# Gathered rows, a first path on cells of 8 steps in four rounds filled by TensorE, and the coupling requested by ScalarE

**Trace summary.** The page is one execution under the profiler, slowest core; times in us unless marked ns, Lnnn a source line. Parts: engine busy times, 40 slices in busy tenths (PEclk is TensorE's granted clock), DMA queues, the critical chain, the costliest instruction groups (busy, mean ns, idle before and its releaser), DMA issues.

```text
span 110.2 us, 2002 instructions; the slowest of 8 cores (105.5 to 110.2 us)
## 1 busy us (share of the span) xinstructions
PE 79.9 (72%) x678; PEld 70.4 (64%) x678; DVE 91.7 (83%) x250; ACT 43.8 (40%) x119; POOL 4.7 (4%) x31
## 2 busy tenths in 40 slices
PE   6920999666098907764479999999999999922470
PEld 6910999544096705744369889899898999821220
DVE  0008976998969999999999999999999999999451
ACT  5005580685356335736487524062842100072000
POOL 8000800000000000000000000000000000000000
PEclk9997559999959999999999999999999999985555
DMA  0168400000000000000000000000000000000022
GB/s 6 77 170 293 144 1 0 6 3 0 0 0 0 0 3 6 0 3 0 0 0 6 0 0 0 0 6 0 0 0 3 0 6 0 0 0 0 0 94 97
DMA packets 2217, 2.55 MB, mean 23 GB/s; under 512 B 544, under 2 KB 1696, under 8 KB 2080
## 3 DMA queue, kind: packets, MB, share of 16 engines
q1 hardware_dynamic: 2208, 2.43, 6.7%
HBM read 1.91 MB, written 0.52 MB: 22 GB/s over the span
## 4 chain that ended last, share of the span: by engine, by line
DVE 42%; issue 7%; PE 3%; ACT 2%; DVEq 0%
DVE p_end L524 4%; DVE cubic L739 4%; DVE mean L524 3%; DVE force L524 3%; DVE point L524 2%; DVE change L802 2%; PE sums L484 2%; DVE path_w L660 1%; DVE y L828 1%; DVE miss L798 1%; DVE q_end L524 1%; DVE y L841 1%; DVE lean L524 1%; DVE mean L727 1%; DVE point L775 1%
## 5 line engine op out<-in xcount | busy, mean ns | idle before, releaser
L449 PEld LDWEIGHTS sums<-tanh_q,coup 128*128 128x128 f32 x256 | 29.6, 192 | 3.8 <-issue 2.9
L449 PE MATMUL sums<-tanh_q,coup 128*128 128x128 f32 x256 | 29.8, 275 | 0.7 <-ACT tanh_q L330 0.7
L411 PE MATMUL sums<-tanh_w,coup_half 128*128 128x64 f16 x144 | 6.1, 198 | 14.5 <-ACT tanh_w L295 14.5
L411 PEld LDWEIGHTS sums<-tanh_w,coup_half 128*128 128x128 f16 x144 | 5.3, 101 | 17.6 <-issue 17.4
L379 PE MATMUL unread<-ones 128*128 128x128 f32 x106 | 15.4, 307 | 1.1 <-POOL ones L502 1.1
L379 PEld LDWEIGHTS unread<-ones 128*128 128x128 f32 x106 | 15.0, 221 | 1.4 <-POOL ones L502 1.1
L295 ACT ACTIVATE tanh_w<-pair_w 128x128 f16<-128x128 f32 x18 | 4.6, 302 | 15.9 <-DVE pair_w L616 14.7
L388 PE MATMUL mixed<-x_t,weight 128*128 128x128 f32 x32 | 6.3, 385 | 5.0 <-DVE weight L543 5.0
L330 ACT ACTIVATE tanh_q<-point 128x512 f32<-128x512 f32 x6 | 3.8, 630 | 14.9 <-DVE point L524 9.9
L388 PEld LDWEIGHTS mixed<-x_t,weight 128*128 128x128 f32 x32 | 6.1, 298 | 5.2 <-issue 5.2
L528 DVE TENSOR_SCALAR place<-place 128x512 f32<-128x512 f32 x1 | 0.4, 427 | 8.5 <-DMA neuron<-neuron_of 8.5
(11 more groups left out here) (145 smaller groups left out, 141.9 us busy)
## 6 DMA issues: line engine op xcount, KB each, us to landing
coup<-coupling SPq DMA_DIRECT2D x1, 1024.0 KB, 9.7
x_t<-x SPq DMA_DIRECT2D x2, 256.0 KB, 8.9
out<-y SPq DMA_DIRECT2D x2, 256.0 KB, 2.0
place<-cond SPq DMA_DIRECT2D x1, 256.0 KB, 6.4
eye<-identity SPq DMA_DIRECT2D x1, 64.0 KB, 7.7
neuron<-neuron_of SPq DMA_DIRECT2D x1, 2.0 KB, 7.3
start<-cond_of SPq DMA_DIRECT2D x1, 2.0 KB, 6.0
bias_t<-bias SPq DMA_DIRECT2D x1, 2.0 KB, 7.6
```

The costliest lines, as they stand in the source:

```text
L411: m = t.matmul(into[:, c], coup_half[:, j, P * c:P * (c + 1)], tanh_w[:, j], start=False, stop=n == 0 and c == j == NC - 1)
L449: m = t.matmul(into[:, c], coup[:, j, P * c:P * (c + 1)], tanh_q[:, h, j], start=c == j == 0, stop=k == STAGES - 1 and c == j == NC - 1)
```

**Timings so far.**

| | before |
|---|---|
| time, median of 3 runs | 112.1 us (111.79 to 113.19) |
| span of the profiled execution, slowest core | 110.2 us |
| spans of the 8 cores | 105.5 to 110.2 us |
| TensorE matmul busy | 79.9 us (72%) |
| VectorE busy | 91.7 us (83%) |
| ScalarE busy | 43.8 us (40%) |
| first path, from first pair to last scans of it | 12.76 to 57.54 us |

**Task.**

```python
# x: (8, 256, 512) = batch, steps, neurons; cond: (8, 512)
ix = (cond + 1) * 0.5 * (512 - 1)              # interpolation along the neurons
x0 = floor(ix); w1 = ix - x0; w0 = 1 - w1
x = x + w0 * x[..., clip(x0)] + w1 * x[..., clip(x0 + 1)]      # "drive"
q = p = cond
for t in range(256):                            # classical RK4, DT = 0.01, then clip to +-20
    dq = q - q**3 / 3 - p + x[:, t] + tanh(q) @ coupling.T + bias
    dp = 0.08 * (q + 0.7 - 0.8 * p)
    q, p = rk4_step(q, p); trace[:, t] = q
return x + trace
```

**Patch.** The weight matrix goes; row numbers come from `cond`, and GpSimd gathers rows `x[row]` and `x` (one table row holds both) in four indirect DMAs. The first path is made for all 256 steps at once, on 32 cells of 8 steps, in four rounds; its first guess marches two spans of 128 steps. TensorE averages the drive over cells ahead of it and fills q and p between cell ends behind it. The coupling is loaded in two halves from ScalarE's queue. The sweep's tail gets one sum and one product (`bent`) more, and the bounds of the stopping rule are 4e-2 and 2e-2 where they were 1e-2 and 2.5e-3.

```diff
-W = 64
-GUESSES = 3
+L = 8
+K = T // L
+ROUNDS_ON_PATH = 4
+MARCH = 2
-SWEEP_BOUND = 1e-2
-ROUND_BOUND = 2.5e-3
+SWEEP_BOUND = 4e-2
+ROUND_BOUND = 2e-2
...
@@ sync
+            sp.dma_start(small_t[:], small).then_inc(small_loaded, 16)
+            for b, cs in sets:
+                sp.dma_start(x_t[:, cs], x[:, cs]).then_inc(x_loaded[b], 16)
             sp.dma_start(eye[:], identity).then_inc(eye_loaded, 16)
-            sp.dma_start(coup[:], coupling).then_inc(coup_loaded, 16)
...
@@ scalar
+            for b, cs in sets:
+                act.dma_start(coup[:, cs], coupling[:, cs]).then_inc(coup_loaded[b], 16)
...
+            for b, cs in sets:
+                act.wait_ge(x_loaded[b], 16)
+                for c in range(cs.start, cs.stop):
+                    for i in range(MARCH):
+                        span = slice(i * SPAN, (i + 1) * SPAN)
+                        a.activation(drive[:, c, span], x_t[:, c, span], ACT.Identity, bias=bias_t[:, c:c + 1],
+                                     accum_out=own_sum[:, c, i:i + 1]).then_inc(own_ready, 1)
...
+            a.activation(eighth_eye[:], eye[:], ACT.Copy, scale=1.0 / L).then_inc(eighth_ready, 1)
+            for j in range(L):
+                m = a.activation(lean_eye[j][:], eye[:], ACT.Copy, scale=2.0 * DT / L * (0.5 * (L - 1) - j))
...
+            for r in range(ROUNDS_ON_PATH):
+                act.wait_ge(pair_ready, r + 1)
+                a.activation(tanh_pair[:], pair[:, :, 1:], ACT.Tanh, scale=0.5).then_inc(tanh_pair_ready, 1)
+                a.activation(squared[:], pair[:, :, 1:], ACT.Square, scale=float(np.sqrt(STEP / 24.0))).then_inc(squared_ready, 1)
+                a.activation(half_growing[:], squared[:], ACT.Exp, scale=-3.0, bias=half_cell_step[:, 0:1]).then_inc(half_growing_ready, 1)
+                a.activation(growing[:, :, 1:], squared[:], ACT.Exp, scale=-6.0, bias=cell_step_size[:, 0:1]).then_inc(growing_ready, 1)
+                if r == 0:
+                    for b, cs in sets:
+                        coup_in_brief(b)
+                    act.wait_ge(cells_driven, NC)
+                    a.activation(twice_lean[:], of_lean, ACT.Copy).then_inc(lean_ready_w, 1)
+                    a.activation(by_half(less_sum), halves(of_drive), ACT.Copy, scale=-L * DT).then_inc(less_sum_ready, 1)
...
+            for h in range(NB):
+                act.wait_ge(p_fill_ready, h + 1)
+                a.activation(p[:, :, steps(h)], p_filled[h][:], ACT.Copy, scale=P_FELT).then_inc(p_set, 1)
...
@@ tensor
+            for c in range(NC - 1):
+                drive_of_cells(c)
...
+            for r in range(ROUNDS_ON_PATH):
+                into = sums_w[r % 2]
+                if r:
+                    t.matmul(into, eye[:], cell_drive[:], start=True, stop=False)
+                pe.wait_ge(tanh_pair_ready, r + 1)
                 for c in range(NC):
+                    for j in range(NC):
+                        t.matmul(into[:, c], coup_brief[:, j, P * c:P * (c + 1)], tanh_pair[:, j], start=r == c == j == 0, stop=False)
+                pe.wait_ge(p_sum_ready, r + 1)
+                t.matmul(into, p_eye[:], p_sum[:, :, :K], start=False, stop=False)
+                t.matmul(into, p_eye[:], p_sum[:, :, 1:], start=False, stop=True).then_inc(sums_w_ready, 1)
+                if r == 0:
+                    drive_of_cells(NC - 1)
+                    bridge(0, range(L - 1))
...
+            for h in range(NB):
+                shares(filled[h], part_eye, q_part[:, h], True).then_inc(fill_ready, 1)
+            fill_p(1)
...
@@ gpsimd
+            pool.wait_ge(row_ready, 1)
+            for c in range(NC):
+                g.indirect_dma_start(out=near_rows[:, c], out_offset=None, in_=table,
+                                     in_offset=bass.IndirectOffsetOnAxis(ap=row[:, c:c + 1], axis=0)).then_inc(gathered[c], 16)
...
@@ vector
+            for c in range(NC):
+                dve.wait_ge(gathered[c], 16)
+                axpy(drive[:, c], near_rows[:, c, :T], lower[:, c:c + 1], drive[:, c]).then_inc(drive_ready, 1)
+                axpy(drive[:, c], near_rows[:, c, T:], upper[:, c:c + 1], drive[:, c]).then_inc(drive_ready, 1)
+                v.tensor_scalar(drive_half[:, c], drive[:, c], -DRIVE_FAR, DRIVE_FAR, ALU.max, ALU.min).then_inc(drive_half_ready, 1)
+            for r in range(ROUNDS_ON_PATH):
+                if r:
+                    v.tensor_tensor(plain[:], path[:, :, :K], path[:, :, 1:], ALU.add).then_inc(plain_ready, 1)
+                    v.tensor_tensor(pair[:, :, 1:], plain[:], twice_lean[:], ALU.add).then_inc(pair_ready, 1)
+                    axpy(leaning[:], twice_lean[:], -0.5, plain[:]).then_inc(leaning_ready, 1)
+                    v.tensor_tensor_scan(flat(p_sum), flat(p_lasts), flat(pair), 0.0, ALU.mult, ALU.add).then_inc(p_sum_ready, 1)
+                    v.scalar_tensor_tensor(bend[:], squared[:], 2.0, leaning[:], ALU.mult, ALU.mult).then_inc(bend_ready, 1)
...
+                v.tensor_tensor(gain[:, :, 1:], half_growing[:], part[:], ALU.mult).then_inc(gain_ready, 1)
+                v.tensor_tensor_scan(flat(path), flat(growing), flat(gain), 0.0, ALU.mult, ALU.add).then_inc(path_made, 1)
...
+            v.tensor_scalar(path[:], path[:], -CLAMP, CLAMP, ALU.max, ALU.min).then_inc(clipped, 1)
+            v.tensor_tensor(by_half(q_part), halves(path[:, :, 1:]), halves(path[:, :, :K]), ALU.subtract).then_inc(q_part_ready, 1)
+            for h in range(NB):
+                v.tensor_tensor(in_cells(q, h), filled[h][:].rearrange("p c (k j) -> p c k j", j=L), held(path[:, :, ks].unsqueeze(3), NC, KB, L), ALU.add).then_inc(q_set, 1)
+            for part_of in ("force", "lean", "next force"):
+                ahead(part_of, steps(0), True)
...
@@ vector, the sweep's tail
-                v.tensor_tensor(seen[:], middle(change, CELL // 2 - 1), middle(change, CELL // 2), ALU.add).then_inc(seen_ready, 1)
+                v.tensor_reduce(seen[:], change[:, :, CELL // SAMPLES // 2:T:CELL // SAMPLES].rearrange("p c (k s) -> p c k s", s=SAMPLES), AX.X, ALU.add).then_inc(seen_ready, 1)
...
+                v.scalar_tensor_tensor(seen_more[:], seen[:], 0.25, seen[:], ALU.mult, ALU.mult).then_inc(squared_seen, 1)
+                v.tensor_tensor(bent[:], seen_more[:], middle(q, CELL // 2), ALU.mult).then_inc(bent_ready, 1)
```

More of the change, by code:

```diff
@@ L22 @@
 TB = T // NB
-W = 64
-WINDOWS = T // W
-GUESSES = 3
+L = 8
+K = T // L
+KB = K // NB
+ROUNDS_ON_PATH = 4
+MARCH = 2
+SPAN = T // MARCH
+PER_SPAN = K // MARCH
 SETS = 2
[L30 to L35, removed]
 DT = 0.01
 EPSILON, ALPHA, BETA, CLAMP = 0.08, 0.7, 0.8, 20.0
+FAR, DRIVE_FAR = 3.0, 100.0
 REACH = [0.5 * DT, 0.5 * DT, DT, DT / 6.0]
@@ L84, with program @@
 CELLS = T // CELL
+SAMPLES = 4
 ROUNDS = 2
-def program(nc, x, cond, cond_of, bias, coupling, neuron_of, identity, out):
+def program(nc, x, table, small, coupling, identity, out):
     ctx = ExitStack()
@@ L114, in program @@
+        place, upper, lower, bias_t = (sb(n, [P, NC]) for n in ("place", "upper", "lower", "bias_t"))
+        row, near_row = (sb(n, [P, NC], I32) for n in ("row", "near_row"))
+        beyond = sb("beyond", [P, NC])
         eye = sb("eye", [P, P])
         p_eye = sb("p_eye", [P, P])
-        step_size, half_step, table_loaded = (sb(n, [P, 1]) for n in ("step_size", "half_step", "table_loaded"))
+        step_size, cell_step_size, half_cell_step, table_loaded = (sb(n, [P, 1]) for n in (
+            "step_size", "cell_step_size", "half_cell_step", "table_loaded"))
@@ L117, in program @@
         cell_size, half_cell = (sb(n, [P, 1]) for n in ("cell_size", "half_cell"))
-        eye_brief = sb("eye_brief", [P, P], BF16)
+        eye_brief, twice_eye = (sb(n, [P, P], BF16) for n in ("eye_brief", "twice_eye"))
         share_eye = [sb(f"share_eye{i}", [P, P], BF16) for i in range(4)]
+        eighth_eye, step_eye, nought = (sb(n, [P, P], FP16) for n in ("eighth_eye", "step_eye", "nought"))
+        lean_eye = [sb(f"lean_eye{j}", [P, P], FP16) for j in range(L)]
+        part_eye = [sb(f"part_eye{i}", [P, P], FP16) for i in range(3)]
@@ L120, in program @@
+        bump_eye = [sb(f"bump_eye{j}", [P, P], BF16) for j in range(1, L // 2 + 1)]
         ones = sb("ones", [P, P])
-        minus_eye = sb("minus_eye", [P, P])
         drive = sb("drive", [P, NC, T])
-        p_kept = sb("p_kept", [P, NC, T + 1])
[L126 to L129, removed]
@@ L130, in program @@
-        rest_w = sb("rest_w", [P, NC, 1])
-        tanh_w = sb("tanh_w", [P, NC, W], FP16)
-        p_half_w = sb("p_half_w", [P, NC, W + 1])
+        drive_half = sb("drive_half", [P, NC, T], FP16)
+        own_sum = sb("own_sum", [P, NC, MARCH])
+        push = sb("push", [P, NC, MARCH])
+        at = sb("at", [P, NC, MARCH + 1])
+        pull, leg = (sb(n, [P, NC]) for n in ("pull", "leg"))
+        legs = sb("legs", [P, NC, MARCH])
+        ramp = sb("ramp", [P, PER_SPAN])
+        p_kept = sb("p_kept", [P, NC, T + 1])
@@ new lines, in program @@
```

(195 more changed lines are left out.)

315 lines of the change are left out of this document (121 added, 194 removed).

**Predicted.** VectorE's chain of path rounds was taken to bound the changed stretch, 44.8 us before. 112.1 - 23.1 (earlier first point) + 0.9 (sweep's end) + 1.2 (colder TensorE) = 91.1 us, rounded to 91.0 us, range 86.5 to 97.0 us.

**Outcome.** Slower: a run takes 44.5% more time than it did.

The changed kernel takes 161.38 us (161.19 to 162.28, 4 runs) against 112.29 us before (111.79 to 113.19): 1.445 times as long, 95% interval 1.422 to 1.467. The forecast was 91.0 us.

A forecast was written before the change was run, and what follows sets the result against it.

The forecast's parts named there:

- faster, chance 0.93: Whole kernel: the forecast's chance that the changed kernel beats the one before, with 91.0 us predicted.
- a second sweep at 0.06: Loop after the path: coarser cells leave a path so far off that it sweeps again; chance of slower 0.06.
- about 137 us: Time if the loop sweeps twice: 48 us more, the stretch from 62.27 us to the end at 110.2 us.
- first point: First point of the sweep: forecast near 39.2 us against 62.27 us before, 23.1 us saved.
- first tanh to first point: Sweep's start, from near 34.0 to near 39.2 us: matmuls of 3.84 us, VectorE operations before and after.
- added between first point and decision: Sweep's end: a reduce, two small operations and a matmul more in the chain, 0.9 us.
- Rounds at 3.4 us: First path on VectorE: 3.4 us a round against 3.56 us before; three further rounds end at 30.7 us.
- First path at 20.5 us: Before the rounds: small input, row numbers, gathers, drive; last chunk of drive at 18 us, first path at 20.5 us.
- Last path to first tanh: Behind the rounds: clip, difference, fill matmuls, q, p's fill and ScalarE copies exposed, about 3.3 us, to near 34.0 us.
- Colder TensorE, 1.2 us: At the sweep: an allowance of 1.2 us for a TensorE that arrives colder.

**Why the prediction was wrong.**

**The main cause.** The kernel became slower because the first path of one batch element is not converged after four rounds, and that element's core runs the whole sweep a second time: its decisions are at 92.4 and 156.9 us, 64.5 us apart, while the other seven cores end at 94.3 to 99.8 us. One more round on the path removes it (103.15 us, 0.934 of before), one round fewer gives it to all eight cores (159.83 us), another order of the batch elements moves it to another core (160.5 us there), and doubling the bound on the change removes it with the path left as it is (99.03 us, 0.894 of before).

**The step that failed: "faster, chance 0.93", against a second sweep at 0.06.** The prediction named the second sweep as the way to the other side, but gave its chance without an argument, and put the risk down to the coarser cells. With the same cells of 8 steps and a fifth round no core sweeps twice, so these cells do not by themselves force a second sweep. The prediction treated the change as one of instruction times: twelve rounds to four, at 3.4 us a round. Yet rounds are iterations, and the loop behind them tests what they leave. Each window before had three rounds that started from the last column of the window ahead; after, four rounds must settle 256 steps from a march of two spans that knows neither the gathered rows nor the coupling. The diff also loosened the two bounds of the test, by 4 and by 8 times, which in sums of fourth powers is 256 and 4096 times. That was a hint that the path's leftover had grown, and how near to the test it lay could not be read from any row of the trace before. Since the metric is the slowest of eight cores, one element in eight is enough. The runs show how steep it is: eight, one and no second sweeps for three, four and five rounds. How much of the leftover comes from the march, from the cells of 8 steps or from the missing windows was not tried.

**The price of that side: "about 137 us", measured 161.4 us.** The prediction added to its 91.0 us only the stretch from the first point to the end, 48 us; that makes 139 us, not 137. A second sweep costs 64.5 us. Left out were the renewal of q and p with the restart, 9.8 us up to the first tanh, and 8.2 us from that tanh to the first point (the first intermediate state of RK4, on VectorE); the rest, 46.6 us, is near the 48. In the 8.2 us TensorE had half its clock after 11.38 us of idleness: 32 matmuls took 6.60 us there and 3.83 us in the first sweep of the same core. So of the 70.4 us between forecast and measurement 64.5 are the second sweep, and the other 5.9 are the sum for a sweep on that core, which comes next (161.4 - 64.5 = 96.9 us, forecast 91.0). The Trainium skill, "TensorE: Matmul & The Clock Gate", Part 1, states that the engine falls to 1.2 GHz when idle and comes back to 2.4 GHz with activity; the granted clock here, 0.50 from 102 to 108 us and 0.96 to 1.00 from 108 to 138 us, agrees.

**The sum for a core that sweeps once.** It forecast 91.0 us. The kernel with the doubled bound, which is the changed kernel with one sweep on every core, measured 99.03 us. That is also above the forecast range, which ended at 97.0 us: the sum was too low by itself. By terms, on core 2 of the changed kernel, which was the slowest core before:

| step of the sum | forecast | measured |
|---|---|---|
| first path there | 20.5 us | 25.05 us |
| three further rounds | 10.2 us | 10.2 us |
| last path to first tanh of the sweep | 3.3 us | 4.5 us |
| first tanh to first point | 5.2 us | 5.4 us |
| first point | 39.2 us | 45.2 us (before: 62.3 us) |
| added between first point and decision | 0.9 us | 1.1 us (45.4 us before, 46.6 us after) |

These terms give 112.1 - 17.1 + 1.1 = 96.1 us, which is what core 2 alone would give. The other 2.9 us are the step from core 2 to the slowest core, and 1.6 us of it are the colder TensorE below.

- *Rounds at 3.4 us*: right. The scans are 10.19 us apart over three rounds.
- *First path at 20.5 us*: the mis-sized term, 4.5 us short. It was built on when bytes land, and gathering was not the limit: the last of the four gathers was issued at 11.00 us, a gather took 4.1 us to land, and its rows were first used at 19.52 us. The first x arrives for ScalarE at 8.45 us, its eight sums last until 11.67 us, the march and first guess until about 14.9 us, and only then does VectorE take up the drive: twelve operations from 15.71 to 20.84 us, where the drive had been put at 18 us. Behind them TensorE's last averages and two ScalarE copies release `part` at 23.80 us. It is a chain of small dependent work on three engines.
- *Last path to first tanh*: 1.2 us short. ScalarE stood in line with p: the second half's copy at 38.23 us, two tiny ones, and 0.77 us of its sequencer at the loop's entry, while q was there from 37.8 us.
- *Colder TensorE, 1.2 us*: no row stood behind the term. It was absent on core 2, granted 1.00 from 36 to 78 us, but present on the core that set the time. With the doubled bound core 1 was the slowest at 97.0 us and core 2 took 94.4 us: the first 32 matmuls of the sweep took 5.40 us on core 1 and 3.83 us on core 2 (granted 0.72 and 1.00 from 40 to 46 us), 1.6 us more, and the last path scan of core 1 came 0.9 us later (35.84 against 34.94 us). Both had idled 2.3 us ahead of these matmuls, so that idle time does not tell them apart, and the reason stays open. Three of the eight cores of the changed kernel took the same 5.5 us.
- *A clock loss that the sum had not*: cores 6 and 7 of the changed kernel were granted 0.81 from 46 to 86 us. Core 6 went from first point to decision in 51.4 us and core 1, granted 1.00 from 46 to 66 us and 0.88 from 66 to 86 us, in 46.6 us: 4.8 us. In the kernels with five rounds and with the doubled bound the same two cores had 0.93 to 1.00 over these stretches, so this loss is not in the 99.03 us.

**What to carry to other kernels.**

A change that cuts the iterations ahead of a convergence test is forecast in two parts: what an iteration costs, and whether every input still passes. The first is read from rows; the second isn't, and has to carry most of the uncertainty, above all where the diff moves the bound as well. Where the metric is the slowest core, the last iteration is cheap insurance: here 3.35 us of path against 64.5 us of sweep (in the time, 103.15 us with five rounds against 99.03 us with four and the doubled bound). And look at all cores before any one: seven spans of 94 to 100 us beside one of 159 us name the cause at a glance, where the page of the slowest core alone shows a kernel that seems busier everywhere.

**What the runs showed of the hardware.**

A granted clock of 0.81, between the two levels of 1.2 and 2.4 GHz, held on cores 6 and 7 from 46 to 86 us of the profiled execution of the changed kernel, while core 4 of the same die had 1.00 from 46 to 66 us, all four cores of that die with TensorE busy for the whole of 46 to 66 us; cores 6 and 7 had 1.00 in the kernel with five rounds. The groups of 32 matmuls took 4.44 us at 0.81 on core 6 and 3.73 us at 1.00 on core 4. The Trainium skill, "TensorE: Matmul & The Clock Gate", Part 1, states that a peak-current limiter takes the whole die to 13/16 of the clock once three of its cores run dense matmuls. The level agrees (13/16 is 0.81); that it takes the whole die does not agree with core 4's 1.00 here. That the limiter is what acted here is not shown.

A 4 KB input issued first of all was not used until 4.60 us on core 6 and 6.87 us on core 1, 3.9 and 6.1 us after its issue at 0.74 us, with the coupling's 1 MB requested in the same moment from ScalarE's queue and 512 KB of x behind it on its own queue. A store of 256 KB at the end took 2.0 us on core 1 and 2.5 us on core 6. What the first loads waited for was not tried.
